# A graph kernel's build: edge attributes multiplied in fp32 as loaded, four one-hot products instead of six

**Profiler page.** One profiled execution on the slowest core, in us unless ns is written; L12 is line 12 of the kernel. 1 busy time (PEld: TensorE's weight loads), 2 busy tenths in 40 slices (PEclk: granted clock), 3 DMA queues, 4 the chain that ended last, 5 costly groups with the idle time before them and its releaser, 6 DMA issues.

```text
span 1181.4 us, 39117 instructions
## 1 busy us (share of the span) xinstructions
PE 1089.6 (92%) x16115; PEld 993.7 (84%) x16115; DVE 857.1 (73%) x2323; ACT 629.9 (53%) x1180; POOL 59.7 (5%) x106
## 2 busy tenths in 40 slices
PE   7877777779999999999999899899999999999996
PEld 4666666669999999999974899689989989998885
DVE  5999999975344444344562644689999999999997
ACT  2777777740000000000010502489999999999996
POOL 1000000000111111111000011000000000000000
PEclk9899999999999999999999899999999999999999
DMA  5555555410000000000000000000000000000010
GB/s 80 72 77 78 72 73 77 72 40 2 3 2 3 2 2 3 2 3 2 2 2 1 2 2 2 4 24 13 24 13 24 14 24 13 24 13 24 13 29 14
DMA packets 135932, 28.06 MB, mean 24 GB/s; under 512 B 132609, under 2 KB 133093, under 8 KB 135778
## 3 DMA queue, kind: packets, MB, share of 16 engines
q1 hardware_dynamic: 132816, 25.25, 12.7%
q10 hardware_dynamic: 2962, 0.58, 0.3%
HBM read 24.97 MB, written 0.85 MB: 22 GB/s over the span
## 4 chain that ended last, share of the span: by engine, by line
PE 67%; DVE 10%; ACT 1%; issue 1%; ACTq 0%; DVEq 0%
PE bank L2081 33%; PE bank L2211 15%; PE bank L2207 7%; DVE Mr L1635 3%; PE bank L2024 3%; PE bank L2277 3%; PE bank L2016 2%; PE bank L1816 1%; DVE Mr L1645 1%; PE bank L2167 1%; ACT Mr L974 1%; PE bank L2103 1%; DVE spare L1591 1%; DVE F L1519 0%; PE bank L2008 0%
## 5 line engine op out<-in xcount | busy, mean ns | idle before, releaser
L2081 PE MATMUL bank<-GH,C 128*128 128x128 f16 x7100 | 397.7, 219 | 0.0
L2081 PEld LDWEIGHTS bank<-GH,C 128*128 128x128 f16 x7100 | 396.9, 98 | 0.1
L2211 PE MATMUL bank<-F,Mr 128*128 128x260 f16 (+1 forms) x2538 | 315.1, 258 | 6.7 <-DVE Mr L1645 3.5
L2211 PEld LDWEIGHTS bank<-F,Mr 128*128 128x128 f16 x2538 | 211.0, 97 | 27.4 <-DVE Mr L1645 4.3
L1635 DVE TENSOR_TENSOR Mr<-Mr,C 128x640 f16<-128x640 f16 x461 | 211.0, 483 | 21.7 <-ACT Mr L974 19.6
L818 ACT ACTIVATE plo<-bank 128x256 f32<-128x256 f32 (+1 forms) x84 | 30.1, 360 | 355.7 <-PE bank L2081 346.1
L1266 DVE TENSOR_TENSOR S<-bank,plo 128x256 f32<-128x256 f32 (+1 forms) x84 | 33.1, 394 | 211.6 <-ACT plo L818 211.6
L2207 PE MATMUL bank<-FN,C 128*128 128x130 f16 x1850 | 177.4, 220 | 0.3
L974 ACT ACTIVATE Mr<-cold,eaT 128x640 f16<-128x640 f32 x231 | 172.0, 820 | 9.2 <-PE bank L2211 7.1
L974 ACT ACTIVATE Mr<-eaT 128x640 f16<-128x640 f32 x230 | 171.2, 819 | 7.2 <-PE bank L2211 6.0
L1864 PE MATMUL bank<-ohk,ohp 128*128 128x100 f16 (+3 forms) x1452 | 114.3, 214 | 61.0 <-ACT C L758 36.3
(11 more groups left out here) (277 smaller groups left out, 1030.4 us busy)
## 6 DMA issues: line engine op xcount, KB each, us to landing
raw<-in_edges_dram SPq DMA_DIRECT2D x237, 68.0 KB, 2.4
cold<-minus_dram SPq DMA_DIRECT2D x10, 320.0 KB, 3.3
eaT<-minus_dram SPq DMA_DIRECT2D x9, 320.0 KB, 3.3
xs<-in_x_dram SPq DMA_DIRECT2D x1, 800.0 KB, 4.5
out_dram<-xs SPq DMA_DIRECT2D x4, 160.0 KB
raw<-in_edges_dram ACTq DMA_DIRECT2D x5, 68.0 KB, 3.2
dsts<-in_dst_dram SPq DMA_DIRECT2D x1, 240.0 KB
dsts<-in_dst_dram ACTq DMA_DIRECT2D x1, 180.0 KB
```

The lines of the kernel that those rows point to most:

```text
L2081: last = pe.matmul(bank[:, b, jj * 2 * D:(jj + 1) * 2 * D], C[:, t, (t0 + jj) * P:(t0 + jj + 1) * P], GH[:, par, t, :], start=t == 0 and j ...
L2211: return pe.matmul(bank[:, k, a_:z_], Mr[:, mi % RB, j * P:(j + 1) * P], F[:, t, a_:z_], start=start, stop=t == T - 1)
```

**Timings so far.**

| | before |
|---|---|
| median of 3 runs | 1184.88 us (1183.76 to 1185.15) |
| the profiled execution's own time | 1183.23 us |
| its span | 1181.4 us |
| VectorE busy, 50 to 230 us | 180.0 of 180 us |
| TensorE busy, same stretch | 129.9 us |
| ScalarE busy, same stretch | 136.7 us |
| granted TensorE clock, same stretch | 1.00 |
| `rest` (L1064), VectorE, whole span | 39.2 us in 44 instructions |
| last one-hots of the build end at | 247.86 us |

**Task.**

```python
# layer 0: ten hops over the same edges
for _ in range(10):
    agg = segment_sum((h * norm_src[:, None])[src], dst)
    h = 0.9 * (agg * norm_dst[:, None]) + 0.1 * h0
# layer 1: 32 attributes an edge
msg = x[src] + (edge_attr @ We + be)
out = segment_sum(msg, dst) + x
# layer 2: two hops; layer 3: attention with 4 heads, over the same edges
```

**Change tried.** The attributes are no longer split. TensorE takes them as fp32 weights straight from `raw`, 32 attributes and a column of ones, which GpSimd writes over the source column once the keys have been made from it; source and destination now lie behind the attributes. The products of two windows are done in each of a group's first six steps, and the signal that frees a portion of `raw` comes from TensorE. `ohj` becomes fp32. The signal that frees one-hot buffers comes right behind the one-hot products, of which there are four instead of six over the same columns. The bias joins the weights as row 32, and eaT is copied out in two pieces.

```diff
-    PART = ((0, 0, 6), (1, 2, 6), (1, 6, 11), (2, 6, 11), (2, 11, 13), (3, 9, 13))
+    PART = ((0, 0, 6), (2, 6, 13), (1, 2, 11), (3, 9, 13))
     NODES = ((0, 6), (2, 11), (6, 13), (9, 13))
...
-            ohj = bb("ohj", [P, 2, W, NC], F16)
-            eahl = bb("eahl", [P, NC, 2 * DE + 1], F16)
+            ohj = bb("ohj", [P, 2, W, NC], F32)
...
-                        sp.wait_ge(s_lo, i * 4 + (par * 2 + half + 1))
+                        sp.wait_ge(s_eaused, i * 4 + (par * 2 + half + 1))
                         load_half(g, par, half)
...
+            for g in range(G):
+                pool.wait_ge(s_ki, g + 1)
+                pool.memset(raw[:, g % 2, :, :, SRC:SRC + 1].bitcast(F32), 1.0).then_inc(s_pad, 1)
...
-            def high_attrs(i, k, u):
-
-                w0, w1_ = HALVES[u]
-                act.wait_ge(s_raw[k % 2], i * (16 * WG) + 16 * WG * (k // 2 + 1))
-                act.activation(eahl[:, w0 * K:w1_ * K, 0:DE], attrs(k % 2, w0, w1_), ACT.Copy).then_inc(s_hi, 1)
-
-            def low_attrs(i, k, u):
-
-                w0, w1_ = HALVES[u]
-                act.wait_ge(s_dif, i * 4 + (k * 2 + u + 1))
-                act.activation(eahl[:, w0 * K:w1_ * K, DE:2 * DE], attrs(k % 2, w0, w1_), ACT.Copy, scale=LO).then_inc(s_lo, 1)
...
-                    if w == 3:
-                        low_attrs(i, par, 1)
-                    if more and w == 9:
-                        low_attrs(i, par + 1, 0)
-                    if more and w in (5, 10):
-                        high_attrs(i, par + 1, w // 10)
...
-            def rest(i, k, u):
-
-                w0, w1_ = HALVES[u]
-                v.wait_ge(s_hi, i * 4 + (k * 2 + u + 1))
-                v.tensor_tensor(attrs(k % 2, w0, w1_), attrs(k % 2, w0, w1_), eahl[:, w0 * K:w1_ * K, 0:DE], ALU.subtract).then_inc(s_dif, 1)
...
-                    pe.matmul(pk[r][:, T * j0:T * j1], ohp[:, o, k], ohk[:, o, a_:a_ + T * (j1 - j0)], start=q_ == 0, stop=q_ == len(PART) - 1)
+                    last = pe.matmul(pk[r][:, T * j0:T * j1], ohp[:, o, k], ohk[:, o, a_:a_ + T * (j1 - j0)], start=q_ == 0, stop=q_ == len(PART) - 1)
+                last.then_inc(s_ohused, 1)
                 if not (first and w < LAG):
                     pe.wait_ge(s_evict, wi + (1 + AGO - LAG))
                     sums_of(wi - LAG, False)
-                if w in (0, HALVES[1][0]):
-                    pe.wait_ge(s_lo, g * 2 + (1 + (w > 0)))
...
-                for k, (j0, j1) in enumerate(NODES):
-                    ch = w * K + k
-                    last = pe.matmul(pea[par][0:65, w * W + j0:w * W + j1], eahl[:, ch, :], ohj[:, par, j0:j1, ch], start=False, stop=w == WG - 1 and k == K - 1)
-                last.then_inc(s_ohused, 1)
+                for w_ in range(min(2 * w, WG), min(2 * w + 2, WG)):
+                    for k, (j0, j1) in enumerate(NODES):
+                        last = pe.matmul(pea[par][0:EA, w_ * W + j0:w_ * W + j1], raw[:, par, w_, k, 0:EA].bitcast(F32), ohj[:, par, j0:j1, w_ * K + k], start=False, stop=w_ == WG - 1 and k == K - 1)
+                    if w_ in (HALVES[0][1] - 1, WG - 1):
+                        last.then_inc(s_eaused, 1)
```

More of the change, by code:

```diff
@@ L55, in gnn_kernel @@
     EC = DE + 2
+    SRC = DE
+    DST = DE + 1
+    EA = DE + 1
     H = att_s.shape[1]
@@ L113, in gnn_kernel @@
         ident16 = spare[:, 2 * P:NG * P // 2].bitcast(F16)
-        row64 = sb("row64", [S1, 1], F32)
+        last_row = sb("last_row", [EA, 1], F32)
         eps_c = sb("eps_c", [P, 1], F32)
@@ L236, in gnn_kernel @@
         g_sd = gb(2, F32)
-        g_ea = gb(2 * DE + 2, F16)
+        g_ea = gb(EA + 1, F32)
         g_one = gb(2, F16)
-        g_tmp = gb(DE, F32)
         g_rows = gb(2 * D, F16)
@@ L312, in back @@
             return RING if w >= RING else max(k for k in range(WG) if k % RING == w) * -1 + WG + w
-        def attrs(par, w0, w1_):
-            return raw[:, par].bitcast(F32).rearrange("p w k c -> p (w k) c")[:, w0 * K:w1_ * K, 2:]
         def by_act(h, b, t):
@@ L503, in gnn_kernel @@
         s_hi = sem("s_hi")
-        s_dif = sem("s_dif")
-        s_lo = sem("s_lo")
+        s_pad = sem("s_pad")
+        s_eaused = sem("s_eaused")
         s_v = sem("s_v")
@@ L545, in _ @@
                 sp.dma_start(vecs[:, j_:j_ + 1], i_[:, None]).then_inc(s_w, 16)
-            sp.wait_ge(s_lo, (G - 1) * 2)
+            sp.wait_ge(s_eaused, (G - 1) * 2)
             sp.wait_ge(s_ohj, G)
@@ L622, in _ @@
             pool.memset(one16[:], 1.0).then_inc(s_ones, 1)
-            pool.memset(row64[:], 0.0).then_inc(s_g, 1)
+            pool.memset(weS, 0.0).then_inc(s_ones, 1)
+            pool.memset(last_row[:], 0.0).then_inc(s_g, 1)
             pool.memset(eps_c[:], EPS).then_inc(s_cst, 1)
@@ L626, in _ @@
             pool.wait_ge(s_cst, 1)
-            pool.memset(row64[D:S1, :], 1.0).then_inc(s_cst, 1)
+            pool.memset(last_row[DE:EA, :], 1.0).then_inc(s_cst, 1)
             pool.wait_ge(s_cst, 2)
@@ L636, in _ @@
             pool.memset(C[:, :, NW:TP], 0.0).then_inc(s_iota, 1)
-            pool.memset(eaT[0:S1, NW:TP], 0.0).then_inc(s_iota, 1)
-            pool.memset(eahl[:, :, 2 * DE:2 * DE + 1], 1.0).then_inc(s_iota, 1)
-            pool.wait_ge(s_iota, 10)
+            pool.memset(eaT[0:S1, :], 0.0).then_inc(s_iota, 1)
+            pool.wait_ge(s_iota, 9)
+            for g in range(G):
+                pool.wait_ge(s_ki, g + 1)
+                pool.memset(raw[:, g % 2, :, :, SRC:SRC + 1].bitcast(F32), 1.0).then_inc(s_pad, 1)
             pool.wait_ge(s_x, 16)
@@ L670, in general_hop @@
                         pool.indirect_dma_start(out=g_rows[0:GE, :], out_offset=None, in_=gh_d,
-                                                in_offset=bass.IndirectOffsetOnAxis(ap=g_raw[0:GE, 0:1], axis=0)).then_inc(which[0], 16)
+                                                in_offset=bass.IndirectOffsetOnAxis(ap=g_raw[0:GE, SRC:SRC + 1], axis=0)).then_inc(which[0], 16)
             for kk in range(9):
@@ L708, in _ @@
                     pool.indirect_dma_start(out=g_rs[0:GE, :], out_offset=None, in_=ts_d,
-                                            in_offset=bass.IndirectOffsetOnAxis(ap=g_raw[0:GE, 0:1], axis=0)).then_inc(g_gaths, 16)
+                                            in_offset=bass.IndirectOffsetOnAxis(ap=g_raw[0:GE, SRC:SRC + 1], axis=0)).then_inc(g_gaths, 16)
                 pool.wait_ge(g_tab3, 32)
@@ L715, in _ @@
                         pool.indirect_dma_start(out=g_rs[0:GE, :], out_offset=None, in_=ts_d,
-                                                in_offset=bass.IndirectOffsetOnAxis(ap=g_raw[0:GE, 0:1], axis=0)).then_inc(g_gaths, 16)
+                                                in_offset=bass.IndirectOffsetOnAxis(ap=g_raw[0:GE, SRC:SRC + 1], axis=0)).then_inc(g_gaths, 16)
                         pool.indirect_dma_start(out=g_rd[0:GE, :], out_offset=None, in_=td_d,
-                                                in_offset=bass.IndirectOffsetOnAxis(ap=g_raw[0:GE, 1:2], axis=0)).then_inc(g_gathd, 16)
+                                                in_offset=bass.IndirectOffsetOnAxis(ap=g_raw[0:GE, DST:DST + 1], axis=0)).then_inc(g_gathd, 16)
         @block.scalar
@@ L732, in _ @@
                 act.dma_start(raw[:, 0, w0 + w], edges[bass.ds(s, SLOT), :].rearrange("(k p) c -> p k c", p=P)).then_inc(s_raw[0], 16)
-            for o_, i_ in ((weS[0:DE, :], We), (weS[DE:2 * DE, :], We), (weS[2 * DE:S1, :], be[None, :]), (w1[0:D, :], W1), (w1[D:P, :], W1)):
+            act.wait_ge(s_ones, 3)
+            for o_, i_ in ((weS[0:DE, :], We), (weS[DE:EA, :], be[None, :]), (w1[0:D, :], W1), (w1[D:P, :], W1)):
                 act.dma_start(o_, i_).then_inc(s_w1, 16)
-            act.wait_ge(s_iota, 10)
+            act.wait_ge(s_iota, 9)
             def positions(i, k):
@@ L784, in build_group @@
                         act.activation(weS[:], bank[0:S1, 6, P:P + D], ACT.Copy).then_inc(s_weS, 1)
-                act.activation(eaT[0:S1, bass.ds((i * 2 + par) * (WG * W), WG * W)], pea[par][0:65, 0:WG * W], ACT.Copy).then_inc(s_eaev, 1)
+                act.activation(eaT[D:S1, bass.ds((i * 2 + par) * (WG * W), WG * W)], pea[par][DE:EA, 0:WG * W], ACT.Copy)
+                act.activation(eaT[0:EA, bass.ds((i * 2 + par) * (WG * W), WG * W)], pea[par][0:EA, 0:WG * W], ACT.Copy).then_inc(s_eaev, 1)
             act.wait_ge(s_ones, 1)
@@ L789, in _ @@
             positions(0, 0)
[L790 to L793, removed]
+            act.wait_ge(s_w1, 4 * 16)
             act.activation(w1[D:P, :], w1[D:P, :], ACT.Copy, scale=1.0 / LO).then_inc(s_wes, 1)
-            act.activation(weS[DE:2 * DE, :], weS[DE:2 * DE, :], ACT.Copy, scale=1.0 / LO).then_inc(s_wes, 1)
             build_group(0, 0, True, False)
@@ L1048, in keys @@
                         v.wait_ge(s_ohj, i * 2 + k)
-                    v.tensor_scalar(ki[:, 0], edge[:, :, :, 0], 7, None, ALU.arith_shift_right).then_inc(s_kt, 1)
```

(45 more changed lines are left out.)

**Effect.** Run time went up by 1.8%.

The kernel became slower: 1204.41 us (median of 4 runs, 1199.88 to 1213.39) against 1184.94 us, ratio 1.0177 with an interval of 1.0133 to 1.022. The profiled execution took 1213.39 us, the slowest of the four, with a span of 1211.6 us, so what its trace shows is more than the median execution lost. The time follows the clock: the four took 1199.88, 1201.29, 1207.53 and 1213.39 us with a granted clock over the whole span of 0.974, 0.970, 0.962 and 0.958.

What follows compares the result with a forecast made beforehand. The loads' loop, 21.0 us over two groups, was taken to bound the build at 10.5 us a group; with three free groups and shorter one-hot products it ends 1 to 6 us sooner, giving 1181.5 us, range 1168 to 1191.

Steps and rivals of the forecast that it cites:

- VectorE would have some 1.5 us less to do in a group: VectorE in the build: subtractions out, 1.78 us a group; one-hots from 0.46 to perhaps 0.7 us; 10.3 to about 8.7 us.
- The forecast of 1152 us for loads that are no limit: Whole kernel if the loads did not limit the build: some 1152 us, held unlikely.
- the late release would take this back: Loads in the build: buffer freed nearly 4 us later, after the third step's products, so groups take 10.5 us, not 8.7.
- a loop of 21.0 us over two groups: Loads in the build: 11.0 us from release to landing, then 10 us of VectorE and TensorE work and latency.
- the first issue: SyncE's loads: 1.6 us pass from a buffer's release to the first issue, with later issues 0.57 us apart.
- an fp32 product: TensorE in a group's first three steps: 24 products of 33 columns, estimated at 0.07 us each.
- the first three groups would run freely: Start of the build: the first three groups are not held by the loop of the loads.
- together the build ends 1 to 6 us sooner: End of the build: free first groups and fewer one-hot products outweigh the loop, uncertain by half a microsecond.
- The strongest way to the other side: TensorE in the build: fp32 products of 0.1 us make the loop 21.7 us; nine rounds give 1188 us.

**Why the prediction was wrong.**

**Main cause.** The change frees the loaded buffer late, at TensorE's third and sixth step, so that VectorE waits for loads; that takes back what VectorE gained. What makes the kernel slower is the clock of TensorE: in every third group or so it falls from 2.4 to 1.2 GHz for 7 to 14 us, in six of eight cases after TensorE had paused for 1.1 to 1.3 us ahead of a group and then worked unbroken through its fp32 products. The falls are what the forecast lacked. With nothing but four idle products put into the pause, 0.85 us of useless work a group, the time went from 1204.4 to 1192.9 us and the falls in the profiled execution from eight to two. With the buffer freed early and the same fp32 products it was 1180.5 us with one fall.

The four executions of the changed kernel say the same: from 1199.9 us at a granted clock of 0.974 over the span to 1213.4 us at 0.958 the time at half clock (twice what the clock is short of 1, times the span) grows by some 39 us and the kernel by 13.5 us, 0.34 us for each us at half clock. With 21 us of half clock behind the build, as in the trace, the kernel without a fall in its build would by that rate take some 1186 us, an estimate, which is what the kernel before takes.

**That VectorE would have some 1.5 us less to do in a group: right.** The subtractions went (1.78 us a group) and the node one-hots rose from 455 to 751 ns. With bf16 products and an early release groups took 9.0 us, and the kernel 1164.4 us. The forecast of 1152 us for loads that are no limit was too low for this kernel: groups took 9.0 us and not 8.7, some 6 us in 22, and three of its falls of the clock cost 1.6 us each. The Trainium skill, page "VectorE: DVE Perf Modes", section "What auto-detection actually checks", says that the fast mode of a two-source operation needs 16-bit tensors throughout; the 751 ns of the fp32 output against the 455 ns of the fp16 one agree.

**That the late release would take this back: right in its size.** The forecast had a loop of 21.0 us over two groups, from the release over eleven issues, the landing and VectorE's work to the next release. At full clock it measured 20.6 us (from the third step of one group at 187.03 us to that of the group after next at 207.67 us) and 21.0 us (152.36 to 173.35 us). Of its terms the first issue came sooner, 1.1 us after the release and not 1.6, and TensorE's steps were a little longer, 1.17 us each with 0.076 us for an fp32 product (0.07 forecast) and some 0.2 us of pause ahead of each batch. Groups at full clock thus took about 10.4 us, where 10.5 was forecast, against 10.3 before.

**That the first three groups would run freely: wrong.** It was worth nearly 5 us of the forecast, 1.6 us a group. VectorE waited for the loads in each of them, by 1.35, 2.20 and 1.39 us, and from the first node one-hots to the fourth they took 32.2 us (20.07 to 52.25 us) against 33.9 us before. So even at full clock the build would have ended about when it did before.

**The step that failed: "together the build ends 1 to 6 us sooner".** Above all it priced TensorE at full clock throughout, as the trace of before showed it in mid-build. In the middle of the changed kernel's build 54 us of 180 ran at 1.2 GHz. At half clock a step with eight fp32 products takes 1.9 us in place of 1.2, and TensorE, no longer with slack, hands that to the build: three groups took 34.7 us (third steps at 152.36 and 187.03 us), where three at full clock take 31 by the loop. Seven such triples in 21 groups cost 3.7 us each at that rate, 26 us; from the four triples between 84.41 and 221.36 us (137 us in 12 groups, 11.4 a group) it is 1.0 us a group or 21 us. The profiled build ended 28.3 us later (279.71 against 251.41 us), the median run was 19.5 us slower.

**What the fp32 products and the late release cost, by taking each away.** From 1204.4 us, bf16 products alone gave 1181.9, the early release alone 1180.5, both 1164.4. Each is worth 16 to 18 us once the other is gone and 22 to 24 us while it is there. Taking either away ends the loss (ratios of 0.996 and 0.997 to the kernel before). With the early release alone the limit is TensorE itself: 10.1 us a group, with VectorE waiting 19.0 us for it from 50 to 230 us. The forecast had not added up a whole group of TensorE; it would have shown that the loads were not the only thing at 10 us.

**The strongest way to the other side** was put down to dearer fp32 products, 0.1 us each and 1188 us. They were not dearer; the clock was, and this was not among the ways that the forecast named.

**Four one-hot products in place of six** changed nothing by themselves: put into the kernel before alone, 1185.6 us against 1184.1, with an interval that holds no difference.

**What to carry to other kernels.**

When a buffer is handed from an engine that read it early to one that reads it late, add up the whole loop from release to the next release, with issues and landing; it can take back all that the bound engine gains. When the change also leaves TensorE with pauses between dense stretches, price TensorE at both clocks, not at the clock of the trace before. A copy by an engine with time to spare that frees the buffer early (0.83 and 0.75 us of ScalarE a group here) was worth 24 us.

**What was not expected of the hardware.**

- The clock fell after pauses of little more than a microsecond. Before the fall at 105 us TensorE had stood for 1.15 us from 102.2 us; before those at 143 and 173 us it had stood for most of 137 to 138 and of 170 to 171 us. Every pause of over 1 us in the build, six in all, was followed by a fall. But such a pause is neither enough nor needed. In the kernel before TensorE paused for 1.2 and 1.4 us in every group (from 165 to 166 us it did nothing) and kept 2.4 GHz from 37 us on; there it paused again within some microseconds, and in the changed kernel it worked on without one. And two of the eight falls came behind a pause of only 0.52 us, and of the two falls with four idle products one came in a pause of 2.3 us and one, at 151 us, behind no pause of even 0.4 us. What exactly tips the clock stays open; that the falls become rare when four idle products stand in the pause makes it likely that the pause is a part of it. The Trainium skill, page "TensorE: Matmul & The Clock Gate", section "A second HAM failure mode: psum-queue depth-cycling", tells of a kernel whose clock swings because of short idle times between its groups of matmuls. This case agrees in kind, with eight falls with the pauses and two and one when they are filled, but two of the eight had no such pause ahead of them.
- Less work on TensorE did less for the clock than the early release. With bf16 products it was busy for 147.5 us of 180 and had 0.92 (0.85 in the changed kernel); with fp32 products and early release it was busy for 168.4 us and had 0.98.
- The same kernel does not fall equally often. Three of 25 executions of the kernel before had a granted clock of 0.969 over the span and took 1194.1 to 1195.2 us; the others had 0.983 to 0.992 and took 1181.8 to 1185.7 us.
- Useless work made a kernel faster, by 11.6 us of medians, or 1.2% of the ratio to the kernel before.
